# A clearing of 384 numbers on GpSimd behind each gather, and half the room for its descriptors

### What is the reference?

```python
h = relu(layernorm(x))
x = x + segment_sum((h @ W.T + b)[src] * edge_weight[:, None], dst, 6250)
h = relu(layernorm(x))
m = [relu(concat(h[src], h[dst]) @ W1[t] + b1[t]) @ W2[t] + b2[t] for t in range(4)]
agg = segment_sum(m[edge_type], dst, 6250)       # per edge, the message of its type
r, z = sigmoid(i_r + h_r), sigmoid(i_z + h_z)    # i_*: agg @ W_ih.T + b_ih, h_*: h @ W_hh.T + b_hh
n = tanh(i_n + r * h_n)
x = x + (1 - z) * n + z * h
```

### What does the change do?

GpSimd clears a spare buffer of 128 partitions x 384 numbers behind each of the gathers of both layers, each clearing waiting for the semaphore of the one before. The program is built with 8192 bytes per partition for the descriptors of GpSimd's transfers; without the argument it is 16384.

```diff
+        pace = sb("pace", [P, 384])
...
+        rests = [0]
+
+        def rest(eng):
+            if rests[0]:
+                eng.wait_ge(s["rested"], rests[0])
+            eng.memset(pace[:, :], 0.0).then_inc(s["rested"], 1)
+            rests[0] += 1
...
         def octet_rows(eng, o, table):
...
                 eng.indirect_dma_start(slot0(o % R0)[:, t, 0:D], None, table,
                                        bass.IndirectOffsetOnAxis(src_t[:, k:k + 1], 0)).then_inc(s_g0[o % R0][t // GT], 16)
+                rest(eng)
...
         def f1_pool(eng):
...
                     eng.indirect_dma_start(slot1(g % R1)[:, t, :], None, p_rows,
                                            bass.IndirectOffsetOnAxis(src4_t[:, k:k + 1], 0)).then_inc(s_g1[g % R1], 16)
+                    rest(eng)
...
-    nc = bacc.Bacc("TRN2", target_bir_lowering=False, num_devices=1)
+    nc = bacc.Bacc("TRN2", target_bir_lowering=False, num_devices=1, dynamic_dma_scratch_size=8192)
```

More of the change, by code:

```diff
@@ L259, in gnn_program @@
             "stats0 sqrt0 norm0_a norm0_d norm0_p zeroed xs_pad tab tab_t tab_c tab_m tab_e "
-            "idx0 dv0 hot0 out0 acc0 "
+            "idx0 dv0 hot0 out0 acc0 rested "
             "idx1 hot1 tr1 tc1 exp1 sum1 relu1 out1 acc1 "
```

### What did one profiled run look like?

How to read it: one execution, slowest core, us unless ns; L and a number is a source line. 1 busy time by engine, 2 the same in 40 slices (tenths; PEclk the granted TensorE clock), 3 DMA queues, 4 the chain that set the end, 5 groups by cost and what they waited for, 6 DMA issues and landing times.

```text
span 2573.5 us, 23703 instructions
## 1 busy us (share of the span) xinstructions
PE 1310.1 (51%) x6646; PEld 1115.4 (43%) x6646; DVE 891.4 (35%) x2541; ACT 557.2 (22%) x1506; POOL 1578.2 (61%) x1675
## 2 busy tenths in 40 slices
PE   1133445444343443444524666566566665666567
PEld 1132333323232333332314665566565555655566
DVE  4532222222222232222313344344433443443345
ACT  1522323223222232222400111111111111111112
POOL 7266666666666666666366666566666666666652
PEclk7556666666666666666757677776777777777778
DMA  6212222223222232222323333333333333333332
GB/s 149 69 50 67 81 71 73 77 67 83 69 75 75 66 84 69 74 76 71 96 64 92 85 96 90 89 96 91 90 91 96 93 87 97 91 91 88 97 89 64
DMA packets 176166, 213.72 MB, mean 83 GB/s; under 512 B 53637, under 2 KB 121955, under 8 KB 175530
## 3 DMA queue, kind: packets, MB, share of 16 engines
q0 software_dynamic: 53184, 109.03, 17.1%
q1 hardware_dynamic: 121602, 102.33, 13.9%
q10 hardware_dynamic: 1244, 0.79, 0.1%
HBM read 176.43 MB, written 35.56 MB: 82 GB/s over the span
## 4 chain that ended last, share of the span: by engine, by line
another core or an unknown queue 38%; issue 22%; PE 16%; DVE 13%; ACT 9%; DVEq 2%; DMA 0%; SPq 0%; ACTq 0%
ACT accs L1442 5%; PE bank L1851 5%; PE bank L1840 4%; DVE hot L1727 3%; PE bank L1586 2%; DVE hotT L1732 2%; DVE accs L1775 2%; PE bank L1544 2%; PE bank L1864 1%; DVEq L787 1%; DVE rows L1742 1%; DVE xs L1383 1%; DVEq L1775 1%; PE bank L1561 0%
## 5 line engine op out<-in xcount | busy, mean ns | idle before, releaser
L1269 POOL DMA_INDIRECT accs<-h_tab,src_t x775 | 731.6, 944 | 393.5 <-issue 221.6
L1667 POOL DMA_INDIRECT G<-p_tab,src_t x336 | 317.5, 945 | 229.5 <-DVE rows L1742 100.4
L1851 PE MATMUL bank<-hot,rows 128*128 128x128 f32 x1662 | 320.9, 343 | 261.2 <-issue 151.8
L1667 POOL DMA_INDIRECT edge<-p_tab,src_t x335 | 316.5, 945 | 192.9 <-DVE rows L1742 99.7
L1840 PE MATMUL bank<-qwin,hotT 128*128 128x128 f32 x1662 | 305.8, 334 | 224.7 <-issue 126.0
L1851 PEld LDWEIGHTS bank<-hot,rows 128*128 128x128 f32 x1662 | 288.3, 253 | 295.6 <-issue 180.3
L1544 PE MATMUL bank<-accs 128*125 128x133 f32 x1662 | 305.9, 355 | 211.4 <-ACT accs L1430 109.2
L1544 PEld LDWEIGHTS bank<-accs 128*125 128x125 f32 x1662 | 295.0, 262 | 244.5 <-issue 231.9
L1840 PEld LDWEIGHTS bank<-qwin,hotT 128*128 128x128 f32 x1662 | 265.0, 239 | 238.1 <-issue 132.2
L1296 DVE COPY accs<-edge 128x8 f32<-128x8 f32 x104 | 19.2, 185 | 662.8 <-remote 592.8
L1442 ACT ACTIVATE accs<-accs,edge 128x128 f32<-128x128 f32 x775 | 233.3, 388 | 0.0
(11 more groups left out here) (175 smaller groups left out, 1380.6 us busy)
## 6 DMA issues: line engine op xcount, KB each, us to landing
qwin<-q_tab SPq DMA_DIRECT2D x416, 64.0 KB
nodew<-key_tab SPq DMA_DIRECT2D x52, 256.0 KB
nodehot<-key_tab SPq DMA_DIRECT2D x52, 256.0 KB
accs<-h_tab,src_t POOLq DMA_INDIRECT x775
p_tab<-st SPq DMA_DIRECT2D x25, 224.0 KB
p_tab<-hot SPq DMA_DIRECT2D x25, 224.0 KB
q_tab<-st SPq DMA_DIRECT2D x25, 224.0 KB
q_tab<-hot SPq DMA_DIRECT2D x25, 224.0 KB
```

The source lines that it names most:

```text
L1269: eng.indirect_dma_start(slot0(o % R0)[:, t, 0:D], None, table, bass.IndirectOffsetOnAxis(src_t[:, k:k + 1], 0)).then_inc(s_g0[o % R0][t / ...
L1667: eng.indirect_dma_start(slot1(g % R1)[:, t, :], None, p_rows, bass.IndirectOffsetOnAxis(src4_t[:, k:k + 1], 0)).then_inc(s_g1[g % R1], 16)
L1851: ins = eng.matmul(pb[4 + g % 2][:, p * KEYS:(p + 1) * KEYS], rows[:, g % 2, t, :], hot[:, g % NG, t, :], start=t % PR == 0, stop=t % PR = ...
```

### How long did it take before?

| what | value |
|---|---|
| time, median of 3 runs | 2564.11 us (2563.67 to 2575.25) |
| the profiled execution: its time / its span | 2575.25 us / 2573.5 us |
| mean granted TensorE clock | 0.691 of full speed |
| PE busy, share of the span | 1310.1 us, 51% |
| DVE busy | 891.4 us, 35% |
| ACT busy | 557.2 us, 22% |
| POOL busy | 1578.2 us, 61% |
| queue of GpSimd's gathers: packets, MB | 53184, 109.03 |

### Did it help?

Change in run time: +3.5%.

The changed kernel took 2657.48 us (median of 9 runs, 2655.62 to 2659.18), the kernel before beside it 2566.29 us (10 runs, 2558.35 to 2575.25): a ratio of 1.0354, 95% interval 1.0337 to 1.0371, slower by 91 us. The profiled execution has a span of 2657.6 us at a mean granted clock of 0.69. The scatter fell as well: 3.6 us over nine runs, where the kernel before had 17 us over ten. Lines L1269, L1544, L1667 and L1742 of the kernel before are L1278, L1554, L1677 and L1753 here.

What follows compares the result with a forecast made beforehand. GpSimd was to limit both layers at 1.66 us a gather: first layer's gathers to 1412 us, turn to 1446, second layer's to 2825, then 43 us and perhaps a little for gaps: 2875 us, range 2640 to 2960.

Steps and rivals of the forecast that it cites:

- Gathers before the change, one every 1.25 us undisturbed and every 1.43 and 1.52 us in the long run: GpSimd's gathers in layers 0 and 1: consumers set the pace, leaving GpSimd 0.18 and 0.27 us to spare for each gather.
- So I expect 1.25 + 0.41 = 1.66 us for each gather: GpSimd, both layers: undisturbed gather period plus a clearing estimated at 0.41 us, run in turn, makes GpSimd the limit.
- The turn between the layers is as before: From the last gather of the first layer to the first of the second: unchanged at 34 us.
- The sum of the prediction: Whole kernel: 126.3 us start, 1286 us of gathers, 34 us turn, 1379 us of gathers, 43 us end.
- allowance for gaps: Whole kernel: perhaps a little more time for gaps around the new instruction, included in the forecast of 2875 us.
- The halved room costs nothing: GpSimd's descriptor room: halving it costs nothing, since the waits shown look like ring slots and not like missing room.
- The other side: Clearing hides in the 0.30 us behind each gather, period 1.35 us, consumers stall less: 2550 us; faster by over 0.5% 0.06.

### Why was the prediction half right: the direction held, the size was over three times too large?

The change was forecast to cost 309 us and cost 91. The main cause is the one forecast. GpSimd does a gather and the clearing behind it one after the other, and these two with the gap between them, 0.95 + 0.43 + 0.17 = 1.55 us, became the limit of both layers: GpSimd's share of the chain of waits is 88%, and it waits for a ring slot no more, after 427 us of such waits before. With 768 numbers cleared instead of 384 the kernel took 3156.5 us (one run), where 2657 us and 0.31 us more for each of 1606 gathers make 3155; with the halved room alone it did not move beyond its noise (2542.9 us against 2540.9). With the clearings of one layer alone the kernel took 2619.3 us (layer 0) and 2581.0 us (layer 1) against 2540.0, so both layers carry a part.

**Gathers before the change, one every 1.25 us undisturbed and every 1.43 and 1.52 us in the long run.** Right, and this is why 0.30 us more for each gather cost so little: 0.18 us of it in layer 0 and 0.27 us in layer 1 filled time in which GpSimd had waited for slots.

**"So I expect 1.25 + 0.41 = 1.66 us for each gather."** This step failed. The clearing was sized well, 0.433 us. But the 0.30 us seen between two gathers were taken for a fixed cost, and only 0.17 us of them stay when an instruction stands between, so that a gather starts every 1.55 us. With a clearing of 0.12 us (16 numbers) the period was 1.26 us, against 1.25 us without one, so about 0.13 us behind each gather were open to other work. In layer 0 this mis-sized 775 periods by 0.11 us, 82 us. In layer 1 the period was 1.58 us, as some clearings were longer there, which makes 69 us.

**"The turn between the layers is as before", and so the start and the end.** This step failed too. The first gather from the table came at 102.7 us and not at 126.3, the turn took 18 us and not 34, the end 23 us and not 43: 59 us less than forecast. The sum of the prediction, 2868 us without its allowance for gaps, less 82, 69 and 59 us is 2658 us; the measured span is 2657.6 us.

The turn and the end follow GpSimd's pace. With 384 or 768 numbers cleared in layer 0 the turn took 17 to 18 us, otherwise 27 to 37; with as many in layer 1 the end took 22 to 23 us, otherwise 41 to 47. The start is another matter. There GpSimd had waited 27.8 us for a slot and 14.8 us for the table, and now waits for neither, while its first 56 gathers take 17 us longer. ScalarE and VectorE had stood still for long at the start of the kernel before: ScalarE's longest idle time in the first 120 us was 20.8 us, and 15 to 33 us in the three runs with no clearing or one of 16 numbers in layer 0, against 7 to 11 us in the four kernels with 192 numbers or more there. The instruction of ScalarE that ended the 20.8 us, and the same one in the changed kernel:

```profile
69.65 1.66 ACT L440 ACTIVATE src_t<-bank 128x416 int32<-128x416 f32 x2 [20.77 <-remote]
```

```profile
28.79 1.69 ACT L441 ACTIVATE src_t<-bank 128x416 int32<-128x416 f32 x2
```

Part of the 24 us at the start is scatter between executions and chips: without clearings in layer 0 the first gather from the table came at 107.4, 115.3 and 126.3 us.

**The halved room costs nothing.** Right: with it alone, and no clearing, the ratio was 1.0011 (0.9989 to 1.0033).

**The other side: the clearing hides in the gap, and the evener gathers spare the consumers their stalls.** A third of it was true. The gap hid 0.13 of 0.43 us, and the consumers did lose their stalls, but with GpSimd as the limit only the start, the turn and the end could gain by it. With 192 numbers cleared the kernel was 1.0% faster than before (2513.3 us against 2540.9, ratio 0.9862 to 0.9940). There a gather can start every 1.39 us, less than the 1.43 and 1.52 us of the kernel before, and there are fewer stalls; that these two effects make the gain is argued, not shown.

What stays open is what those stalls are. In the kernel before TensorE crept through an octet in the middle of its matmuls, which have no wait among them in a half octet; the timeline of PE there:

```profile
717.80 1.30 PE L1544 MATMUL bank<-accs 128*125 128x133 f32 x10
719.48 0.27 PE L1544 MATMUL bank<-accs 128*125 128x133 f32 x1 [0.37 <-issue]
720.88 0.27 PE L1544 MATMUL bank<-accs 128*125 128x133 f32 x1 [1.13 <-issue]
722.31 0.62 PE L1544 MATMUL bank<-accs 128*125 128x133 f32 x4 [1.15 <-issue]
```

and in the changed kernel in a like stretch:

```profile
708.55 2.11 PE L1554 MATMUL bank<-accs 128*125 128x133 f32 x8 [4.68 <-ACT accs L1452]
714.72 2.14 PE L1554 MATMUL bank<-accs 128*125 128x133 f32 x8 [4.06 <-ACT accs L1452]
```

In the kernel before GpSimd started no gather between 717.05 and 722.68 us, so these stalls fall into a time in which it waited itself. The traces give a count, of one execution each: the matmuls that wait for no semaphore and began over 0.9 us after the matmul of the same line before them. These are 109 in the kernel before (a gather can start every 1.25 us), 136 with the halved room alone (1.25 us), 144 with 16 numbers cleared (1.26 us), 52 with 192 (1.39 us), 1 with 384 (1.55 us) and none with 768 (1.87 us). With the clearings in layer 0 alone 112 of 113 lie in layer 1, with those in layer 1 alone all 23 lie in layer 0. So the stalls go with how densely gathers can follow one another, layer by layer, and not with there being an instruction between them. Why is not shown: the gathers themselves are no slower in landing, a median of 1.2 to 1.3 us from the end of the instruction to the end of its last packet both before and after. The labels "remote" and "issue" in the trace of the kernel before are of little help here, as it holds 10,016 records of semaphore updates where that of the changed kernel holds 35,259.

### What carries over to other kernels?

Take the slack of an engine off its period before pricing what is added to it, then price the new period from the instruction's own time and not from the distance between two starts: the idle time between two instructions of a kind may be partly free for a third. When an engine becomes the limit, the turns and the end of its stages get shorter too, as its consumers keep up with it; that gave back 35 us here, and the start another 24 us, against 143 us lost. And what a filler of a few tenths of a microsecond does depends on its size: 16, 192, 384 and 768 numbers gave ratios of 1.004, 0.990, 1.035 and 1.24, each to the kernel before beside it.

### What did the runs show of the hardware?

The clearing begins as the gather's instruction ends, within 0.01 us of it (0.95 us and then 0.43 us in the rows of the changed kernel). The Trainium skill says in "DMA: Bandwidth & Descriptors", section "SWDGE vs HWDGE vs iDMA", that for transfers issued by GpSimd its own cores compute the descriptors in software; a gather and a clearing on the same engine in strict turn agree with that.

In layer 1 of the changed kernel 98 of the 831 clearings took over 0.5 us, and each of the 98 overlapped VectorE's comparison from bf16 to f32, L1743. Overlap alone is not enough: another 98 clearings overlapped L1743 and took no longer than usual. One of the long clearings on POOL, and the DVE of that stretch:

```profile
1818.13 0.95 POOL L1677 DMA_INDIRECT g_more<-p_tab,src_t  x1 [0.16 <-issue]
1819.08 0.70 POOL L1270 MEMSET pace<- 128x384 f32 x1
1819.94 0.95 POOL L1677 DMA_INDIRECT g_more<-p_tab,src_t  x1 [0.16 <-issue]
1820.90 0.43 POOL L1270 MEMSET pace<- 128x384 f32 x1
```

```profile
1818.36 0.68 DVE L1738 TENSOR_TENSOR hot<-bank,key_t 128x512 f32<-128x512 f32 x1
1818.95 0.48 DVE L1743 TENSOR_SCALAR hotT<-nodehot,part 128x512 f32<-128x512 bf16 x1
1819.35 0.72 DVE L1786 TENSOR_TENSOR accs<-bank,accs 128x128 f32 x2
```

The clearing that began 0.13 us after L1743 took 0.27 us longer than the next one. All 98 long clearings began 0.12 us or more after L1743. Of the others, 61 began before L1743; 37 began up to 0.11 us after it, and there it was L1743 that took longer, a median of 0.78 us, where it takes 0.48 us undisturbed. The long clearings raised the mean of a clearing from 0.438 us in layer 0 to 0.458 us in layer 1, and with it the period from 1.555 to 1.578 us. The Trainium skill names such a lock in "SBUF — State Buffer", section "Who interferes with whom": a VectorE instruction in a two-port mode and a GpSimd instruction exclude each other, and the second to come waits. The rows of the changed kernel agree with it in direction: a clearing grows only where L1743 began clearly before it. The 0.27 us of growth are less than the 0.35 us for which the two rows overlap, and that L1743 runs in such a mode is not shown. With 768 numbers cleared the order of the starts does not decide: there 27 of the 208 L1743 began 0.50 to 0.78 us before a clearing, while the gather ahead of it ran, and it was L1743 that took a median of 1.74 us, while none of the 1662 clearings took over 0.77 us. Why is open.
